# Splitting the row maxima of an attention kernel before they are turned, instead of after

### What does this kernel compute?

```python
x = x + 0.5 * ffn(layernorm(x))        # ffn: x + msa(ln1(x)), then x + moe(ln2(x))
x = x + attn(layernorm(x))             # rotary, softmax over 512 keys
x = x + 0.5 * ffn(layernorm(x))

def msa(x):                            # x is 8 x 512 x 128
    attn = einsum("bhnd,bhmd->bhnm", q, k) / sqrt(8)
    attn = softmax(attn, axis=-1)      # max over the keys is subtracted
    y = einsum("bhnm,bhmd->bhnd", attn, v)
    return y @ w_proj
```

### Which lines change?

The three parts are now made before the turning. Right after the last reductions of a group, VectorE splits the 16 columns of maxima on all 128 partitions into 3 x 16 columns of bfloat16 (four operations, SBUF to SBUF). TensorE turns these 48 columns at once, in bfloat16, into the first 48 partitions of the bank. VectorE copies the turned rows out in one operation, and two transfers instead of six bring them into Q, three rows each. The bank is free after that copy.

```diff
@@ -434,10 +436,11 @@
             at = (2 * (p % 2) + i) * S
             return (spare if apart(b) else usual)[1 + p // 2][:, at:at + S]
 
-        def max_part(n, i, rows):
-
-            at = (n % 2 * MAX_ROWS + i) * P
-            return c.maxT[rows, at:at + P]
+        def maxima_of(n):
+            return cols(c.maxima, 16 * (n % 2), 16).rearrange("p (t m) -> p t m", t=2)
+
+        def max_part(n, i):
+            return cols(c.max_parts, MAX_COLS * (n % 2), MAX_COLS).rearrange("p (t i m) -> p t i m", t=2, i=MAX_ROWS)[:, :, i, :]
 
         def bank_of(*name):
 
@@ -459,6 +462,9 @@
         def mcol(n, j, qt):
 
             return 16 * (n % 2) + 8 * (j % 2) + 4 * (j // 2) + qt
+
+        def turned_max(bank):
+            return bank[0:MAX_COLS, 0:P // 2].bitcast(BF16)
 
         def filled(eng, *name):
             eng.wait_ge(s.filled, turns[name].end)
@@ -619,12 +625,15 @@
             def rows_of_max(n):
 
                 g = n % SLOTS
-                sp.wait_ge(s.max_split, n + 1)
+                if n:
+                    released(sp, "rows", n)
+                else:
+                    sp.wait_ge(s.first, 2)
                 for tile in range(2):
-                    for i in range(MAX_ROWS):
-                        r = TILE * tile + ROWS + i
-                        sp.dma_start(c.Q[r:r + 1, g * KSLOT:(g + 1) * KSLOT].rearrange("i (a n) -> i a n", n=P),
-                                     max_part(n, i, slice(8 * tile, 8 * tile + 8))).then_inc(s.max_rows[g], 16)
+                    r = TILE * tile + ROWS
+                    sp.dma_start(c.Q[r:r + MAX_ROWS, g * KSLOT:(g + 1) * KSLOT].rearrange("i (a n) -> i a n", n=P),
+                                 c.maxT[8 * MAX_ROWS * tile:8 * MAX_ROWS * (tile + 1), n % 2 * P:(n % 2 + 1) * P])\
+                        .then_inc(s.max_rows[g], 16)
 
             def opening():
                 if label == 0:
@@ -883,9 +892,9 @@
 
             def turn_max(n):
 
-                released(pe, "max", n, QT - 1, J - 1)
+                pe.wait_ge(s.split, n + 1)
                 bank = bank_for("rows", n) if n else outp
-                ins = nc.tensor.transpose(bank[0:16, 0:P], c.maxima[:, 16 * (n % 2):16 * (n % 2) + 16], c.ident[:, :])
+                ins = nc.tensor.transpose(turned_max(bank), cols(c.max_parts, MAX_COLS * (n % 2), MAX_COLS), c.ident_half[:, :])
                 if n:
                     fill(ins, "rows", n)
                 else:
@@ -1282,27 +1291,30 @@
                                         c.banks[:, k * S:(k + 2) * S].rearrange("p (m n) -> p m n", m=2),
                                         AX.X, ALU.max).then_inc(s.freed, 2)
 
+            def split_max(n):
+
+                released(dve, "max", n, QT - 1, J - 1)
+                rest = c.max_rest[:, :].rearrange("p (t m) -> p t m", t=2)
+                link(nc.vector.tensor_copy(max_part(n, 0), maxima_of(n)))
+                link(nc.vector.tensor_tensor(rest, maxima_of(n), max_part(n, 0), ALU.subtract))
+                link(nc.vector.tensor_copy(max_part(n, 1), rest))
+                nc.vector.tensor_tensor(max_part(n, 2), rest, max_part(n, 1), ALU.subtract).then_inc(s.split, 1)
+
             def copy_rows(n):
 
                 if n >= 2:
-                    dve.wait_ge(s.max_rows[(n - 2) % SLOTS], 32 * MAX_ROWS * ((n - 2) // SLOTS + 1))
+                    dve.wait_ge(s.max_rows[(n - 2) % SLOTS], 32 * ((n - 2) // SLOTS + 1))
                 if n:
                     bank = bank_of("rows", n)
                     filled(dve, "rows", n)
                 else:
                     bank = outp
                     dve.wait_ge(s.first, 1)
-                whole, rest, out = bank[0:16, 0:P], c.max_rest[:, :], [max_part(n, i, slice(0, 16)) for i in range(MAX_ROWS)]
-                link(nc.vector.tensor_copy(out[0], whole))
-                ins = nc.vector.tensor_tensor(rest, whole, out[0], ALU.subtract)
+                ins = nc.vector.tensor_copy(cols(c.maxT, n % 2 * P, P), turned_max(bank))
                 if n:
                     freed(ins, "rows", n)
-                    released(dve, "rows", n)
                 else:
                     ins.then_inc(s.first, 1)
-                    dve.wait_ge(s.first, 2)
-                link(nc.vector.tensor_copy(out[1], rest))
-                nc.vector.tensor_tensor(out[2], rest, out[1], ALU.subtract).then_inc(s.max_split, 1)
 
             def normalise(n):
                 filled(dve, "out", n)
@@ -1526,13 +1538,17 @@
                         yield
 
             def main():
+                split_max(0)
                 copy_rows(0)
                 all_maxima(1)
+                split_max(1)
                 for n in range(last):
                     for kt in range(QT):
                         if n + AHEAD < last:
                             take_max(n + AHEAD, kt, 0)
                             take_max(n + AHEAD, kt, 1)
+                            if kt == QT - 1:
+                                split_max(n + AHEAD)
                         group(n, kt)
                         norms(n, kt)
                         choices(n, kt)
@@ -1794,7 +1810,8 @@
         c.zero = sb("zero", [P, 1])
         c.ident, c.upper, c.ones = sb("ident", [P, P]), sb("upper", [P, P]), sb("ones", [P, P])
         c.maxima = sb("maxima", [P, 32])
-        c.maxT, c.max_rest = sb("maxT", [16, 2 * MAX_ROWS * P], BF16), sb("max_rest", [16, P])
+        c.max_parts, c.max_rest = sb("max_parts", [P, 2 * MAX_COLS], BF16), sb("max_rest", [P, 16])
+        c.maxT, c.ident_half = sb("maxT", [MAX_COLS, 2 * P], BF16), sb("ident_half", [P, P], BF16)
         c.warm = sb("warm", [P, 1])
         c.recip = sb("recip", [P, 4 * QT * J])
         c.logits, c.onehot, c.rank = sb("logits", [P, 2 * QT * E]), sb("onehot", [P, 2 * QT * E]), sb("rank", [P, 2 * RANKS])
```

More of the change, by code:

```diff
@@ L49 @@
 MAX_ROWS = 3
+MAX_COLS = 16 * MAX_ROWS
 VPAIR = 3 * V1
@@ L234, in _ @@
             dve.wait_ge(s.spread, 2)
+            nc.vector.tensor_copy(c.ident_half[:, :], c.ident[:, :])
             nc.vector.tensor_copy(c.blocks[:, :], c.blocks_i[:, :])
@@ L414, in stream @@
     if True:
-        s = sems(ctx, nc, f"s{label}", "filled freed evacuated first max_split recip max_rows:5 q_loaded:5 k_loaded:5 "
+        s = sems(ctx, nc, f"s{label}", "filled freed evacuated first split recip max_rows:5 q_loaded:5 k_loaded:5 "
                  "scores probs pv out_copied links dve_links first_stored:2 var_ready std_ready normed renormed stats:2 moments:2 added combined roped hi lo:2 "
@@ L675, in main @@
                 for g in range(SLOTS):
-                    sp.wait_ge(s.max_rows[g], 32 * MAX_ROWS * len(range(g, last, SLOTS)))
+                    sp.wait_ge(s.max_rows[g], 32 * len(range(g, last, SLOTS)))
                 if label == 0:
@@ L1041, in step @@
                 if kt == 0:
-                    pe.wait_ge(s.max_rows[n % SLOTS], 32 * MAX_ROWS * (n // SLOTS + 1))
+                    pe.wait_ge(s.max_rows[n % SLOTS], 32 * (n // SLOTS + 1))
                     if m < last:
```

### What does the profiler show before the change?

One profiled execution on the slowest core, in us unless ns is written; L12 is line 12 of the kernel. 1 busy time (PEld: TensorE's weight loads), 2 busy tenths in 40 slices (PEclk: granted clock), 3 DMA queues, 4 the chain that ended last, 5 costly groups with the idle time before them and its releaser, 6 DMA issues.

```text
span 1477.6 us, 35518 instructions
## 1 busy us (share of the span) xinstructions
PE 1311.4 (89%) x12036; PEld 545.1 (37%) x12036; DVE 1226.2 (83%) x2000; ACT 1079.3 (73%) x2124; POOL 759.8 (51%) x1141
## 2 busy tenths in 40 slices
PE   3799999899989895999999989999999899988995
PEld 1122232233239882222322222223222233324895
DVE  6899999999955256999999989999999999995541
ACT  2478878787785562787888877888887778877563
POOL 6535455653236685645665465344445665223753
PEclk8799999999999996999999999999999999999998
DMA  3433322322112413312222222221222122111234
GB/s 85 121 99 91 82 77 73 87 69 58 42 31 62 115 53 107 88 44 65 67 66 55 56 65 57 77 56 45 67 67 58 51 71 74 38 29 39 79 107 121
DMA packets 106113, 103.25 MB, mean 70 GB/s; under 512 B 35632, under 2 KB 77680, under 8 KB 105936
## 3 DMA queue, kind: packets, MB, share of 16 engines
q1 hardware_dynamic: 78112, 60.56, 15.8%
q0 software_dynamic: 21216, 36.63, 8.5%
q10 hardware_dynamic: 6608, 3.79, 0.9%
HBM read 54.81 MB, written 44.01 MB: 67 GB/s over the span
## 4 chain that ended last, share of the span: by engine, by line
PE 54%; DVE 26%; issue 9%; DMA 3%; ACT 3%; SPq 2%; POOL 2%; DVEq 0%; ACTq 0%; POOLq 0%
DVE maxima L1281 19%; PE banks L913 17%; PE banks L900 11%; PE banks L881 9%; PE banks L1633 4%; PE banks L1642 4%; PE banks L941 2%; PE banks L967 2%; ACT work L1252 2%; PE banks L923 1%; DVE max_rest L1297 1%; DVE maxT L1296 1%; PE banks L983 1%; POOL by_token L1616 1%; PE banks L948 1%
## 5 line engine op out<-in xcount | busy, mean ns | idle before, releaser
L1281 DVE TENSOR_REDUCE maxima<-banks 128x2 f32<-128x1024 f32 x768 | 896.0, 1213 | 78.5 <-PE banks L881 76.4
L1252 ACT ACTIVATE work<-banks 128x512 f32<-128x512 f32 x1536 | 816.6, 600 | 176.8 <-PE banks L900 164.8
L881 PE MATMUL banks<-K,Q 48*128 48x512 bf16 x1536 | 470.0, 395 | 66.8 <-DVE maxima L1281 52.2
L900 PE MATMUL banks<-Q,K 51*128 51x512 bf16 x1536 | 490.8, 388 | 40.9 <-DVE max_rest L1297 26.0
L913 PE MATMUL banks<-work,V 128*18 128x256 f32 x6144 | 485.7, 389 | 3.2 <-ACT work L1252 1.1
L900 PEld LDWEIGHTS banks<-Q,K 51*128 51x128 bf16 x1536 | 111.7, 93 | 271.6 <-issue 108.3
L913 PEld LDWEIGHTS banks<-work,V 128*18 128x18 f32 x6144 | 103.7, 96 | 285.8 <-issue 215.7
L881 PEld LDWEIGHTS banks<-K,Q 48*128 48x128 bf16 x1536 | 98.4, 94 | 223.4 <-DVE maxima L1281 150.4
L579 POOL TENSOR_TENSOR full<-full,hi 128x512 f32<-128x512 f32 x40 | 46.5, 1163 | 181.4 <-ACT hi L1127 101.4
L1696 DVE COPY work<-w 128x512 f32 x88 | 41.9, 477 | 70.5 <-PE banks L1633 57.8
L1642 PE MATMUL banks<-w,work 128*128 x736 | 99.8, 279 | 0.6 <-ACT work L1676 0.6
(11 more groups left out here) (197 smaller groups left out, 1428.2 us busy)
## 6 DMA issues: line engine op xcount, KB each, us to landing
Q<-q_scratch SPq DMA_DIRECT2D x188, 96.0 KB, 2.2
q_scratch<-hi POOLq DMA_DIRECT2D x100, 128.0 KB, 3.3
Q<-maxT SPq DMA_DIRECT2D x576, 2.0 KB
K<-k_scratch SPq DMA_DIRECT2D x188, 48.0 KB
K<-k_scratch SPq DMA_DIRECT2D x188, 32.0 KB
k_scratch<-hi POOLq DMA_DIRECT2D x40, 128.0 KB
work<-sorted_x SPq DMA_DIRECT2D x76, 66.0 KB, 1.9
w<-in_w SPq DMA_DIRECT2D x16, 256.0 KB, 2.8
```

Source lines behind the costliest of these rows:

```text
L881: fill(nc.tensor.matmul(bank, q4[rows, n % SLOTS, j // 2, qt * P:(qt + 1) * P], k4[rows, n % SLOTS, j // 2, :], start=True, stop=True), "m ...
L900: nc.tensor.matmul(scp[place % EXPS][:, :], k4[rows, n % SLOTS, j // 2, kt * P:(kt + 1) * P], q4[rows, n % SLOTS, j // 2, :], start=True, ...
L1252: nc.scalar.activation(prob[:, kt, j ^ 1, :], scp[plan.scores[x] % EXPS][:, :], ACT.Exp, scale=SCALE).then_inc(s.probs, 1)
L1281: nc.vector.tensor_reduce(c.maxima[:, at:at + 9:8], c.banks[:, k * S:(k + 2) * S].rearrange("p (m n) -> p m n", m=2), AX.X, ALU.max).then_ ...
```

### What were the times without the change?

| what | value |
|---|---|
| median of 3 runs | 1478.72 us (1478.25 to 1479.85) |
| profiled execution, its span | 1479.35 us, 1477.6 us |
| busy over the span: PE, DVE, ACT, POOL | 89%, 83%, 73%, 51% |
| busy from 900 to 1100 us: PE, DVE, ACT, POOL | 186.21, 190.90, 164.46, 89.02 us |
| L1304, L1305 (96 each): median, longest | 215, 1151 ns; 280, 1270 ns |
| turning of the maxima, L888, at 802.49 us | 0.28 us |
| transfers Q<-maxT, L626 | 576, 2.0 KB each |
| who waited for max_rest (L1297): PE banks L900 | 26.0 us, 51 times |

### What did the forecast say?

The prediction took VectorE and TensorE to bound the kernel together. Of 0.25 us less per group, 24 us in all on VectorE, it counted three quarters, 18 to 19 us, giving 1460 us, range 1443 to 1477.

### What happened to the run time?

Run time went up by 2.4%.

The changed kernel takes 1512.35 us (median of 6 runs, 1509.95 to 1520.46) against 1478.99 us for the kernel before in the same comparison: ratio 1.0236, 95% interval 1.0210 to 1.0263, so 33 us slower. The forecast was 18 to 19 us faster.

What follows compares the result with a forecast made beforehand.

Steps and rivals of the forecast that it cites:

- The step that failed: Score bank of the turned rows: free after one operation instead of two, which TensorE had waited 26.0 us for; no separate gain.
- the ring of banks absorbs VectorE's stop better: Between sets of reductions on VectorE: one stop becomes two short ones, which the score banks absorb better; no size given.
- VectorE's work: Split and copy: 0.97 us per group instead of 1.41, plus 0.2 of stalls; about 0.25 less, 24 us in all.
- three quarters: Share of VectorE's 24 us counted as gain, as neither engine binds alone and the tails have no maxima: 18 to 19 us.
- TensorE's turning: Transposition of the maxima on TensorE: 0.28 us in float32, perhaps 0.1 to 0.2 us less in bfloat16.
- The way to the other side: Each of four SBUF split operations stalls as often as today's two: about 1492 us; chance of slower by over 0.2% 0.09.
- The transfers: Bringing the rows into Q: six transfers become two, not waited for today, so they bring nothing.

### Why was the prediction wrong?

**The main cause.** The kernel became slower because the turned maxima (the rows that TensorE makes of a group's maxima by a transposition) hold one of the three PSUM banks of the scores for longer. From the start of the turning to the release, the hold of the bank, it was 1.60 us before and is 2.14 us in the changed kernel. TensorE works in order: while it waits for that bank, it can't fill the banks that VectorE is to reduce, and after such waits its clock falls. VectorE is then idle 47 us more for lack of filled banks (123.7 against 76.4), and the kernel takes 1512 us instead of 1479. With nothing changed in the changed kernel but the copy moved ahead of the second reduction, the hold fell to 1.12 us and the time to 1466.1 us. With nothing changed in the kernel before but the release moved to the last of its four operations, the hold rose to 2.55 us and the time to 1557.9 us.

**The step that failed** said that the score bank comes free after one operation instead of two, and that TensorE gains by it. It counted operations from the turning to the release and left out what else stands between them on VectorE, so the sum had no term for a longer hold. The turning can't start before the split has ended, and the copy stands behind the two reductions that come straight after the split. Before, no split stood between the last maxima and those reductions, so much of them had passed when the turning began. The new order cut the last part from two operations (0.55 us) to one (0.21 us), and raised the time of reductions inside the hold from 1.10 to 1.92 us on average.

**That the ring of banks absorbs VectorE's stop better when it is cut in two short ones** failed with it. The first of the two stops, the split, delays the reductions, and with them the second stop, for which a bank is held. TensorE's direct waits for the bank's release rose from 26.0 to 34.9 us.

**VectorE's work** was sized right. The forecast was 0.25 us less per group after 0.2 us of stalls; measured were 1.13 us for split and copy instead of 1.41, so 0.28 less. What that is worth at an unchanged hold, which the prediction put at three quarters, was not measured: the two kernels with the new split that were faster than the kernel before also hold the bank for less time than it. The four SBUF operations have medians of 174 to 175 ns, as the estimate had, and means of 193 to 259, which is 0.22 us of stalls in a group. On the stalls, the Trainium skill, in "SBUF — State Buffer", section "Who interferes with whom", says that VectorE and GpSimd contend for one pair of ports when a VectorE copy or cast is in a two-port mode, where the one that issues later blocks fully, and when both inputs of a two-input operation are in SBUF while GpSimd reads there. The trace agrees: a cast of 0.17 us that began just after a GpSimd operation of 1.29 us took 1.12 us, and the copy from PSUM, the nearest comparison, took 202 to 217 ns in all 96 cases.

**TensorE's turning** was mis-sized: 0.1 to 0.2 us less was expected of bfloat16, and it went from 0.28 to 0.24 us. With 96 of them that is 4 us.

**The way to the other side** that the prediction named, four operations that stall twice as often as two, did not happen either. The time of 1492 us that it gave is on the right side by luck: the kernel became slower by a mechanism that the prediction didn't name. That VectorE's stalls in the split are not the cause is shown by the two edits of the changed kernel that keep its split as it is: turned one step (a quarter of a group) later it took 1467.0 us, with the copy between the reductions 1466.1 us, and VectorE's split cost more in both than in the changed kernel (1.03 and 1.08 us against 0.92).

**TensorE's wait for the split**, the plainest wait in the trace (up to 3.3 us at a time), is not the cause. It is longer in the kernel that takes 1466.1 us (23.5 us) than in the one that takes 1512.35 us (15.6 us), and in the kernel before with four operations of the split's shape added, whose results nothing reads, awaiting them ahead of the turning changed 1608.5 us to 1602.5 us, within the spread of the runs. It isn't without effect everywhere: in one group, where stalls against GpSimd stretched the split, TensorE waited 1.51 us for it and a fall of the clock followed.

**The clock** took a large part in it. TensorE's idle time as a whole hardly changed (166.2 and 168.2 us), and its busy time rose by 29 us for the same 12036 matmuls. The time at 1.2 GHz rose from 89.7 to 133.1 us, and TensorE was busy for 51.5 us of it before and 99.4 us in the changed kernel. Eight products with V in a row took 0.63 us at 2.4 GHz and 1.06 us at 1.2 GHz. If all work took up to twice its time at 1.2 GHz, up to half of the 48 us between the two, about 24 of the 29 us, would be the clock's. That is an estimate and an upper bound. The clock followed the waits: of its 18 falls between 50 and 1440 us 11 came shortly after a wait for the release of the rows' bank, against 1 of 6 before. In one such group TensorE was busy for 2.58 of the 3.9 us up to the fall, with 0.67 us of waiting for the reductions and 0.65 us for the bank. When the hold was shortened by moving the copy alone, the time at 1.2 GHz came back to 100.9 us. The Trainium skill, in "TensorE: Matmul & The Clock Gate", section "HAM oscillation — how this bites in real kernels", describes that pattern for a kernel that waits for DMA: pauses of TensorE let its clock fall to half and the work behind them starts slow. The trace agrees with it here, with waits for VectorE in place of those for DMA. How much of the 33 us the waits would cost by themselves was not measured, since in no run did the clock stay at 2.4 GHz.

**The transfers.** The prediction said that six transfers becoming two brings nothing, as nobody waits for them. TensorE's matmuls waited 5.2 us for them before, in 3 waits, so little was there to gain; no run changed their number alone. They count elsewhere. Turned one step later, the kernel before waited 73.3 us for its six transfers, which also come behind its four operations, and took 1560 us although its hold was only 1.38 us. The changed kernel, with two, took 1467.0 us when turned one step later. The hold is thus what the change made worse, and not the only thing that sets the time.

### What carries over to other kernels?

When work is moved ahead of a step that takes a shared buffer, measure the hold from the moment it is taken to the moment it is released, with everything that stands between on the engine that releases it, and not the operations of the release alone. On an in-order engine a short operation that frees a buffer belongs ahead of long ones that don't: moving one 0.2 us copy ahead of one 1.2 us reduction was worth 46 us here. A wait can also cost more than its own length, as the clock falls behind it. The plainest wait of a trace is not shown to be the cause as long as no run has kept it and removed the rest: here the kernel with more of it was the faster one.

### What did the runs show of the hardware that was not expected?

- A turning of 48 bfloat16 columns took 236 to 302 ns, one of 16 float32 columns 276 to 383 ns. The medians are 237 and 277 ns, for three times the columns of half the width.
- A copy out of PSUM of 48 x 128 bfloat16 took 206 ns, one of 16 x 128 float32 to bfloat16 268 ns.
- 0.95 us more of hold on one bank in three, in 96 groups, is 91 us of hold, and cost 77 us. 1.02 us less than in the changed kernel gave back 46 us. The time at the lower level was 191.6, 133.1 and 100.9 us for holds of 2.55, 2.14 and 1.12 us; the kernel before, with 89.7 us for 1.60 us, doesn't fit in this row.
